# A two-layer graph network on eight cores: node numbers by one-hot products instead of scattered rows, a four-chunk first group, and later epilogues

## The chip, the cores and the metric

One Trainium2 chip. The same program runs on 8 cores at once, each with its own inputs; no core talks to another. The metric is the device time of the slowest core, in microseconds (us).

## The reference

There are 6144 nodes with 128 features, and an adjacency matrix `adj` of 6144 x 6144. The first layer needs the rows of `adj` only at selected nodes, since its gate is one or zero up to rounding; the second needs all of its own rows.

```python
def reference(x, adj, ...):
    # layer L0
    x_norm = layernorm(x, g_in, b_in)
    logits = x_norm @ Wn + bn
    y_soft = softmax(logits + gumbel(u))            # two classes
    y = one_hot(argmax(y_soft)) + y_soft - stop_gradient(y_soft)
    gate = y[:, 1]
    view2 = (adj * gate[:, None] * gate[None, :]) @ x_norm
    fg = sigmoid(concat([x_norm, view2]) @ Wg + bg)
    fused = fg * (x_norm @ W1 + b1) + (1 - fg) * (view2 @ W2 + b2)
    l0 = layernorm(fused + x, g_out, b_out)
    x = layernorm(x + l0)
    # layer L1: hyperbolic linear step on x (per row norms, tanh, artanh), then
    support = adj @ h(x)
    x = layernorm(x + projections_and_relu(support))
```

For the inputs used, 3149 of the 6144 nodes are selected, which is 24.6 tiles of 128 nodes.

## The kernel before

Nodes are cut into 48 tiles of 128 and 12 chunks of 512. Each core rotates the node order so that its own 768 nodes come first. It computes layer L0 for all nodes and the second product for its own 768 rows.

**Front phase.** A loop over the 12 chunks normalizes x (VectorE statistics, ScalarE `normalize`), transposes it (TensorE L1136, ScalarE L661), computes logits (TensorE L1144), gates (VectorE L855 to L861), and multiplies each row by its gate into the tile PICK (ScalarE L671). `rank` (TensorE L1155, L1156) gives each node the number of selected nodes ahead of it; `place` (VectorE L878) turns it into a row number, and GpSimd scatters the rows of PICK there, into `pick_scratch` in DRAM (L527, 48 indirect DMAs of 129 floats a row, the last float being the node's number). When all are written, SyncE reads them back in rank order into XGF (L409, three DMAs) and VectorE copies the last column into the integers NODE (L882). Only then can GpSimd gather rows of `adj` (L555, L554).

**Units.** The large products run in units of 1 MB of `adj`, through a ring A of six slots. A *dense* unit is 4 tiles of chunk 0 of the output, not gathered (L1220, four fp32 products). A *selected* unit holds gathered rows; most are split into two fp32r halves (high by ScalarE L689, low by VectorE L895) and cost three products a tile (L1160, L1162, L1164), some are left whole (L1213). An *own* unit is 768 columns for the second layer (L1190). Chunks 1 to 10 of the output are taken in pairs, 12 units a pair, then chunk 11 alone, 6 units: a gathered row of a pair is 4 KB. Beyond the 24 tiles that are always there, one more tile is gathered to SPARE and multiplied under a branch (L1175).

**Loops.** `work` writes out the list of units, and cuts it into loops c = 2 to 17. Each loop has 6 selected units while they last, two own units where a chunk of the second layer is ready, and three stages of the epilogues of three chunks: *front* (`l0` on TensorE, L1267 to L1269; `tanh`, `fuse`, `stats1`), *late* (`affine`, `stats2`, `x1`; `tr` L1277 and `mx` L1282 on TensorE) and *back* (curvature terms, `k`, `beta`, which write XT by L1056). Tables of numbers (`DVE_FIRST` and others, and `_TAIL` for the loops behind the last product) give each stage's place in a loop of 24 steps; `first_places` scales them to the length of the loop. Chunk q is at its front in loop q+3 (chunk 0 in loop 2), and its own units are multiplied three loops later. Each engine walks the same list of steps in order. `tr` waits for `v1`, the last of the statistics of `fuse`, since both use the same PSUM banks, and `l0` for `sq1`, the last read of the products of `mx`.

Chunk 0's sums come from the dense units; its gate (`gate`, L985) needs them and the row of gates GB. LAG = 4 leaves four of the twelve dense units behind the front loop.

Of the kernel before, what the change touches and what calls it, by code (L numbers as in the profile page):

```python
# [25 lines left out]
F32 = mybir.dt.float32  # L26
# [14 lines left out]
ROW = P + 1  # L41
SURE = 24
SURE_UNITS = SURE // 2
PW = 2 * CW
WHOLE_UNITS = (5, 11)
WHOLE_AT_ONCE = 2
TAIL_OWN = 14
LOOP = 24
LAG = 4
# [20 lines left out]
DVE_FIRST = {"m2m": -2.17, "affine": -0.77, "q": 1.24, "stats2": 2.38, "gate": 3, "curv0": 3.59, "curv1": 6.59,  # L70
# [4 lines left out]
DVE_TAIL = {"gate": -4.14, "affine": 2.02, "m2m": 2.52, "stats2": 2.98, "q": 6.06, "curv0": 7.68, "nm2": 8.76, "fuse": 9,  # L75
# [6 lines left out]
def chunk_at(c, nch):  # L82

    if c == 2:
        return 0
    return c - 3 if 4 <= c <= nch + 2 else None


def group_of(f, nch):

    if f in (0, nch - 1):
        return (f,)
    return (f, f + 1) if f % 2 else (f - 1, f)


def work(nch):
# [4 lines left out]
    for c in range(2, nch + 6):  # L101
        start[c] = len(steps)
        f = c - 1
        mine = []
        if f < nch:
            half_units = SURE_UNITS // 2
            mine = [("selected", f, k + (half_units if f == group_of(f, nch)[-1] and f < nch - 1 else 0)) for k in range(half_units)]
        q = chunk_at(c - 3, nch)
        if q is not None:
            mine = [("own", f, 2 * q + i) for i in (0, 1)] + mine  # L110
        wait = min(TAIL_OWN, LOOP - 2 * len(mine)) if c > nch else 0
# [5 lines left out]
        if c >= nch:  # L117
            steps += [None] * (LOOP - wait - len(mine) * 2)
    start[nch + 6] = len(steps)
# [3 lines left out]
def build(nc, x, panels, single, dense, near, u, w1, b1, w2, b2, wg, bg, wn, bn, g_in, b_in, g_out, b_out, w_hyp, b_hyp, out):  # L123
# [27 lines left out]
    with ExitStack() as ctx:  # L151
# [242 lines left out]
        def _(sp):  # L394
# [57 lines left out]
            for n in range(1, 3):  # L452
                load_a(n)
# [901 lines left out]
```

## Time and profile before

| what | value |
|---|---|
| median of 3 runs | 587.83 us (585.05 to 596.83) |
| the profiled execution, its time | 587.93 us |
| its span on the slowest core (core 4) | 586.2 us |
| spans of the eight cores | 562.8 to 586.2 us |
| granted TensorE clock, mean of core 4 | 0.866 |
| TensorE busy, core 4 | 443.8 us (76%) |
| VectorE busy | 363.8 us (62%) |
| GpSimd busy | 319.2 us (54%) |
| ScalarE busy | 294.1 us (50%) |
| DMA | 128.22 MB, 219 GB/s on average |

The span runs from the first to the last instruction of a core. The time is 1.7 us longer than the span. Busy shares are averages over stages with different limits, so the table alone doesn't tell what a change in one stage is worth.

### The profile page before, as it was taken

To read this page: it belongs to the slowest core of one execution; us is meant where nothing else is said; L and a number is where in the kernel's file an instruction comes from. 1 tells how busy PE (TensorE), PEld (TensorE's weight loads), DVE (VectorE), ACT (ScalarE), POOL (GpSimd) and SP (SyncE) were. 2 spreads that over 40 slices of the span, in tenths; PEclk is the share of its full clock that TensorE was granted. 3 is DMA by queue.
4 is the path that set the end of the run, shared out by engine and by line. 5 is a ranking of instruction groups with operands and counts; after the bars stand their busy time and mean duration, and the time that the engine had idled before them with its cause. 6 is when DMAs were issued, how large, how long until landed. Compare 5 with 4: busy or idle time off the path is not lost.

```text
span 586.2 us, 6227 instructions; the slowest of 8 cores (562.8 to 586.2 us)
## 1 busy us (share of the span) xinstructions
PE 443.8 (76%) x1635; PEld 295.4 (50%) x1635; DVE 363.8 (62%) x1329; ACT 294.1 (50%) x634; POOL 319.2 (54%) x299
## 2 busy tenths in 40 slices
PE   6725989900909848996889699989999886977670
PEld 2514444300507626674566567766777565654440
DVE  3715433003418439784886969796989587787645
ACT  4716442001405543484474756577476645665723
POOL 3536733745326832777356567666777888343202
PEclk9655889965968969898899799989999998978795
DMA  7859999359955873999459987999698956465200
GB/s 208 291 146 199 163 189 289 65 130 280 301 217 147 257 296 92 329 288 321 173 165 291 309 307 225 326 281 352 203 346 251 337 158 173 151 227 171 69 0 27
DMA packets 44105, 128.22 MB, mean 219 GB/s; under 512 B 5808, under 2 KB 14048, under 8 KB 42272
## 3 DMA queue, kind: packets, MB, share of 16 engines
q0 software_dynamic: 21536, 75.27, 39.6%
q1 hardware_dynamic: 20304, 48.65, 30.1%
q10 hardware_dynamic: 2224, 3.83, 2.7%
q8 instruction: 17, 0.28, 0.2%
q14 instruction: 24, 0.20, 0.1%
HBM read 120.47 MB, written 7.26 MB: 218 GB/s over the span
## 4 chain that ended last, share of the span: by engine, by line
DVE 25%; DMA 24%; PE 20%; issue 13%; POOL 10%; ACT 5%; SPq 3%; ACTq 0%; DVEq 0%; POOLq 0%
DVE AL L895 8%; DMA A<-in_panels_dram,NODE 8%; DMA XGF<-pick_scratch 6%; DMA HBC<-in_b_hyp_dram 5%; POOL A L554 4%; DMA SPARE<-in_panels_dram,NODE 4%; POOL A L555 3%; PE PS L1213 3%; PE PS L1160 2%; PE PS L1162 2%; PE PS L1164 2%; PE PS L1175 2%; DVE BS L821 2%; PE PS L1190 2%; POOL p_inv L585 2%
## 5 line engine op out<-in xcount | busy, mean ns | idle before, releaser
L555 POOL DMA_INDIRECT A<-in_panels_dram,NODE x120 | 132.0, 1100 | 109.0 <-PE PS L1213 40.2
L895 DVE TENSOR_TENSOR AL<-A,AH 128x1024 fp32r<-128x1024 f32 x106 | 129.1, 1254 | 30.8 <-ACT AH L689 28.2
L689 ACT ACTIVATE AH<-A 128x1024 fp32r<-128x1024 f32 x106 | 106.7, 1049 | 69.1 <-DMA A<-in_panels_dram,NODE 52.6
L1160 PE MATMUL PS<-AH,XGH 128*128 128x512 f32 x212 | 75.7, 432 | 19.2 <-DVE AL L895 15.9
L1213 PE MATMUL PS<-A,XGF 128*128 128x512 f32 x104 | 51.7, 632 | 29.9 <-DVE GB L985 29.9
L1190 PE MATMUL PS<-A,XT 128*128 128x384 f32 x192 | 68.9, 509 | 3.7 <-DVE XT L1056 3.7
L1162 PE MATMUL PS<-AL,XGH 128*128 128x512 f32 x212 | 70.3, 407 | 0.0
L1164 PE MATMUL PS<-AH,XGL 128*128 128x512 f32 x212 | 69.6, 403 | 0.0
L527 POOL DMA_INDIRECT pick_scratch<-PICK,PLACE x48 | 46.9, 976 | 29.5 <-issue 28.7
L1160 PEld LDWEIGHTS PS<-AH,XGH 128*128 128x128 f32 x212 | 40.2, 197 | 31.6 <-DVE AL L895 16.8
L1190 PEld LDWEIGHTS PS<-A,XT 128*128 128x128 f32 x192 | 38.0, 201 | 30.4 <-issue 10.8
L585 POOL TENSOR_TENSOR r_rs<-r_v,NHALF 128x4 f32<-128x4 f32 x24 | 29.6, 1232 | 43.0 <-DVE r_v L827 42.6
L1213 PEld LDWEIGHTS PS<-A,XGF 128*128 128x128 f32 x104 | 21.4, 206 | 52.6 <-issue 51.6
L1220 PE MATMUL PS<-A,PICK 128*128 128x512 f32 x96 | 47.0, 644 | 0.0
L1162 PEld LDWEIGHTS PS<-AL,XGH 128*128 128x128 f32 x212 | 41.9, 197 | 9.4
L1164 PEld LDWEIGHTS PS<-AH,XGL 128*128 128x128 f32 x212 | 41.4, 195 | 9.5
L554 POOL DMA_INDIRECT A<-in_single_dram,NODE x24 | 28.6, 1190 | 7.1 <-issue 6.5
L882 DVE CAST NODE<-XGF 128x4 int32<-128x4 f32 (+2 forms) x3 | 0.5, 177 | 50.5 <-DMA XGF<-pick_scratch 50.5
L753 ACT ACTIVATE FU<-FU,r_nm,r_rs 128x128 f32<-128x128 f32 x48 | 19.7, 482 | 21.2 <-DVE r_nm L830 21.2
L1220 PEld LDWEIGHTS PS<-A,PICK 128*128 128x128 f32 x96 | 19.5, 212 | 21.3 <-issue 19.8
L585 POOL TENSOR_TENSOR p_inv<-p_n,NHALF 128x8 f32<-128x8 f32 (+1 forms) x14 | 24.2, 1726 | 9.8 <-DVE p_n L971 9.7
L1268 PE MATMUL PS<-RX,XNT 128*128 128x256 f32 x96 | 28.6, 380 | 0.0
(211 smaller groups left out, 750.8 us busy)
## 6 DMA issues: line engine op xcount, KB each, us to landing
A<-in_near_dram SPq DMA_DIRECT2D x24, 768.0 KB
A<-in_dense_dram SPq DMA_DIRECT2D x12, 1024.0 KB
XNT<-xnt_scratch SPq DMA_DIRECT2D x12, 256.0 KB
XR<-in_x_dram SPq DMA_DIRECT2D x12, 256.0 KB
GB<-gate_scratch SPq DMA_DIRECT2D x12, 256.0 KB
XALL<-in_x_dram SPq DMA_DIRECT2D x2, 1024.0 KB, 13.7
A<-in_panels_dram,NODE POOLq DMA_INDIRECT x120
XGF<-pick_scratch SPq DMA_DIRECT2D x1, 1548.0 KB, 34.4
```

Of the source, the lines that this page charges most:

```text
L527: pool.indirect_dma_start(out=pick_dram, out_offset=bass.IndirectOffsetOnAxis(ap=PLACE[:, t:t + 1], axis=0), in_=PICK[:, t, :], in_offset= ...
L554: return pool.indirect_dma_start(out=out, out_offset=None, in_=single, in_offset=rows)
L555: return pool.indirect_dma_start(out=out, out_offset=None, in_=panels, in_offset=rows, element_offset=(GROUP_NUMBER[f] - 1) * N * PW)
L585: g.tensor_tensor(dst, src, NHALF[:, 0:src.shape[-1]], ALU.pow).then_inc(S[done], 1)
L689: a.activation(high(m), loaded(m), ACT.Copy).then_inc(S["hi"], 1)
L895: v.tensor_tensor(low(m), loaded(m), high(m).bitcast(F32), ALU.subtract).then_inc(S["lo"], 1)
L1160: p.matmul(acc, hi, high(m)[:, cols], start=start, stop=False)
L1162: p.matmul(acc, hi, low(m)[:, cols], start=False, stop=False)
L1164: last = p.matmul(acc, lo, high(m)[:, cols], start=False, stop=stop)
L1190: last = p.matmul(PS[:, 2 + i, 0:OW], XT[:, q % 3, blk(t)], loaded(m)[:, i * OW:(i + 1) * OW], start=q == 0 and t == 0, stop=q == NCH - 1 ...
L1213: last = p.matmul(acc, XGF[:, tile, 0:P], A[:, n % RING, h * HW + cols.start:h * HW + cols.stop], start=begin, stop=end)
L1220: last = p.matmul(PS[:, 0, :], PICK[:, BLK * k + t, 0:P], A[:, n % RING, t * CW:(t + 1) * CW], start=first and t == 0, stop=final and t == ...
```

## The change

1. `place` no longer makes a row number. It splits the rank into tile and slot, and builds from them a one-hot matrix HOT (128 x 128 for each of 4 tiles) and two matrices of 48 columns, which hold a node's number in two parts, at the column of its rank's tile. `number` on TensorE sums 8 small products a chunk into PSUM bank 1; the sum is the list of node numbers in rank order. `node_numbers` writes it as NODE (rows of `adj`) and XNODE (rows of the gated x).
2. SyncE stores PICK in its plain order (`store_gated`, 12 DMAs of 256 KB); GpSimd gathers XGF tile by tile with XNODE (`pick_x`, 128 rows of 512 bytes), eight tiles ahead of the units.
3. The chunks are grouped (0), (1, 2, 3, 4), (5, 6), (7, 8), (9, 10), (11). A row of the four-chunk group is 8 KB in a new input, `wide`; the group takes 24 units of one tile in banks 2, 3, 1, 0.
4. LAG is 8: eight dense units stand behind the front loop instead of four.
5. Chunk 0 keeps its place in loops 2 to 4; chunks 1 to 11 are at their front in loop q+4, and own units come from loop 7 on. The wide group has loops 2 to 4 with 8 units each, the pairs loops 5 to 12 with 5 or 4, chunk 11 loops 13 and 14 with 3. The tail tables serve loops 15 to 18. Gate rows have four buffers; `gate` is placed three steps behind the last unit of a group.
6. `tr` waits for `fused` (the first operation of `fuse`, which alone reads PSUM) and not for `v1`; `l0` waits for `mx_read`, since the squares are now taken from the copy HY. The set-up of the bias (`hyp_setup`) moves from chunks 1, 4, 7 of the front loop to 6, 8, 10, and the seven small vector loads move ahead of the first dense unit.

```diff
 def chunk_at(c, nch):
     if c == 2:
         return 0
-    return c - 3 if 4 <= c <= nch + 2 else None
+    return c - SHIFT if SHIFT + 1 <= c <= nch + SHIFT - 1 else None      # SHIFT = 4
...
+GROUPS = ((0,), (1, 2, 3, 4), (5, 6), (7, 8), (9, 10), (11,))
+BANK = {1: 2, 2: 3, 3: 1, 4: 0}
+WHOLE_WIDE = (0, 1, 2, 11, 23)
-LAG = 4
+LAG = 8
+WIDE_UNITS = 8
+PAIR_UNITS = (5, 4, 5, 4, 5, 4, 5, 4)
+SINGLE_UNITS = 3
...
-                v.tensor_tensor(PLACE[:, gate_cols(k)], rank_cells(k), UNSEL[:, gate_cols(k)],
-                                ALU.subtract).then_inc(S["places"], 1)
+                wait_n(dve, "numbered", k - 1)
+                link(v.tensor_scalar(ranks, rank_cells(k), 1.0 / P, 0.5 / P - 0.5, ALU.mult, ALU.add))
+                link(v.tensor_scalar(tile, ranks, ROUND, ROUND, ALU.add, ALU.subtract))
+                v.tensor_tensor(eq, TILES[:, :]..., tile..., ALU.is_equal)               # 4 x 48
+                link(v.scalar_tensor_tensor(out=ranks, in0=tile, scalar=-float(P), in1=rank_cells(k), op0=ALU.mult, op1=ALU.add))
+                v.scalar_tensor_tensor(out=slot, in0=ranks, scalar=1.0, in1=HARD[:, gate_cols(k)], ...).then_inc(S["slots"], 1)
+                dve.wait_ge(S["slots"], k + 1)
+                v.tensor_tensor(HOT[:, k % 2, :, :], SLOTS[:, :]..., slot..., ALU.is_equal)  # 4 x 128
+                v.tensor_tensor(EQT[:, k % 2, :, :], eq, BASE[:, gate_cols(k)]..., ALU.mult)
+                v.tensor_scalar(EQP[:, k % 2, :, :], eq, LANE[:, 0:1], None, ALU.mult).then_inc(S["eq"], 1)
...
+            def number(k):
+                pe.wait_ge(S["eq"], k + 1)
+                for t in range(BLK):
+                    p.matmul(PS[:, 1, 0:NB], HOT[:, k % 2, t, :], EQT[:, k % 2, t, :], start=k == 0 and t == 0, stop=False)
+                    last = p.matmul(PS[:, 1, 0:NB], HOT[:, k % 2, t, :], EQP[:, k % 2, t, :], start=False, stop=...)
+                last.then_inc(S["numbered"], 1)
...
-                for t in range(BLK * k, BLK * (k + 1)):
-                    pool.indirect_dma_start(out=pick_dram, out_offset=..PLACE.., in_=PICK[:, t, :]).then_inc(S["scattered"], 16)
+                        pool.wait_ge(S["nodes"], 1)
+                        pool.wait_ge(S["xg_stored"], 16 * (NCH + 1))
+                        for t in range(X_AHEAD):                                          # 8
+                            pick_x(t, S[f"xg{XSET[t]}"])
...
+                    if g == WIDE and k + X_AHEAD < SURE:
+                        pick_x(k + X_AHEAD, S[f"xg{XSET[k + X_AHEAD]}"])
...
-                if k == 1:
+                if k == 6:
                     act.wait_ge(S["vecs"], 112)
                     a.activation(JUNK[:, 0:P], HB[:, :], ACT.Square, accum_out=hbs[:, 0:1]).then_inc(S["hb_sq"], 1)
```

The order of VectorE's instructions in the front loop, from the logits of one chunk to the statistics of another. Before:

```order
L846 TENSOR_TENSOR LG<-PS,U 128x8
L848 TENSOR_TENSOR TOP<-LG 128x4
L849 TENSOR_TENSOR LG<-LG,TOP 128x8
L878 TENSOR_TENSOR PLACE<-PS,UNSEL 128x4
L821 BN_STATS BS<-XALL 128x6 x4
```

The same stretch of VectorE in the changed kernel:

```order
L935 TENSOR_TENSOR LG<-LG,TOP 128x8
L963 TENSOR_SCALAR RANKS<-PS 128x4
L964 TENSOR_SCALAR TILE<-RANKS 128x4
L965 TENSOR_TENSOR EQ<-TILES,TILE 128x192
L967 SCALAR_TENSOR_TENSOR RANKS<-TILE,PS 128x4
L968 SCALAR_TENSOR_TENSOR INSIDE<-RANKS,HARD 128x4
L971 TENSOR_TENSOR HOT<-SLOTS,INSIDE 128x512
L973 TENSOR_TENSOR EQT<-EQ,BASE 128x192
L975 TENSOR_SCALAR EQP<-EQ,LANE 128x192
L907 BN_STATS BS<-XALL 128x6 x4
```

Eight instructions stand where one stood, in each of the 12 passes.

GpSimd from the end of the front phase to the first gathered rows of `adj`, before (L518 is a small power for the statistics, L580 the load of the count):

```order
L518 TENSOR_TENSOR RSP<-VP,NHALF 128x4
L527 DMA pick_scratch<-PICK,PLACE 6144x129 x24
L580 TENSOR_LOAD COUNT
L580 ISA x2
L555 DMA A<-in_panels_dram,NODE 128x1024 x14
```

And in the changed kernel, from the last of the set-up of the bias:

```order
L596 TENSOR_TENSOR HBC<-HBC,hbs 128x1
L656 TENSOR_LOAD COUNT
L656 ISA x2
L606 DMA XGF<-xg_scratch,XNODE 128x128 x8
L601 DMA A<-in_wide_dram,NODE 128x2048
L606 DMA XGF<-xg_scratch,XNODE 128x128
L601 DMA A<-in_wide_dram,NODE 128x2048
```

The scatters are gone from GpSimd's queue; eight gathers of x stand ahead of the first gather of `adj`, and one beside each of the next sixteen.

TensorE from the last front product to the first selected unit, before:

```order
L1253 MATMUL PS<-HBC,WH 128x1
L1293 TENSOR_LOAD COUNT
L1293 ISA x2
L1220 MATMUL PS<-A,PICK 128x512 x16
L1213 MATMUL PS<-A,XGF 128x512 x2
L1267 MATMUL PS<-BP,ones 128x384
```

And in the changed kernel:

```order
L1377 MATMUL PS<-HBC,WH 128x1
L1417 TENSOR_LOAD COUNT
L1417 ISA x2
L1341 MATMUL PS<-A,PICK 128x512 x32
L1334 MATMUL PS<-A,XGF 128x512 x2
L1391 MATMUL PS<-BP,ones 128x384
```

Thirty-two dense products stand between the ranks and the first selected product, where sixteen stood.

## Rows read from the trace of the kernel before

**Rows 1.** Stages of core 4: length, busy of PE, PEld, DVE, ACT, POOL, clock, DMA share, GB/s.

```profile
0.00:98.40 98.40, 68.21 (x247) 39.05 (x248) 44.36 (x298) 46.70 (x130) 46.83 (x66) 0.76 0.87 208
116.30:146.10 29.80, 0.00 (x0) 0.00 (x0) 4.68 (x9) 3.34 (x6) 14.52 (x15) 0.59 0.75 198
146.10:219.00 72.90, 50.14 (x164) 32.32 (x164) 31.99 (x62) 31.27 (x48) 33.77 (x29) 0.82 0.76 247
283.00:347.30 64.30, 55.46 (x221) 40.22 (x222) 51.09 (x158) 36.95 (x76) 36.39 (x31) 0.95 0.77 251
347.30:409.20 61.90, 59.24 (x237) 42.81 (x237) 52.08 (x160) 41.75 (x82) 41.84 (x35) 0.97 0.90 287
511.80:562.90 51.10, 36.66 (x121) 23.27 (x121) 37.91 (x206) 30.06 (x86) 15.46 (x13) 0.83 0.39 134
```

**Rows 2.** The same view of two longer or shorter stretches.

```profile
219.00:511.80 292.80, 264.60 (x1038) 189.42 (x1038) 234.23 (x695) 175.20 (x340) 190.69 (x159) 0.95 0.79 254
420.00:440.00 20.00, 19.77 (x86) 14.49 (x85) 17.98 (x61) 12.97 (x30) 16.00 (x13) 1.00 1.01 334
```

**Rows 3.** Timeline, front loop: start, length, what, idle before.

```profile
46.26 0.31 ACT L694 ACTIVATE JUNK<-HB 128x128 bf16<-128x128 f32 x1 [15.15 <-DMA HBC<-in_b_hyp_dram]
19.10 0.21 PE L1155 MATMUL PS<-HARDB,TRI 128*128 128x4 bf16 x1
25.41 0.16 DVE L878 TENSOR_TENSOR PLACE<-PS,UNSEL 128x4 int32<-128x4 f32 x1 [0.46 <-PE PS L1156]
29.96 0.16 DVE L878 TENSOR_TENSOR PLACE<-PS,UNSEL 128x4 int32<-128x4 f32 x1 [0.54 <-PE PS L1156]
57.12 5.12 PE L1220 MATMUL PS<-A,PICK 128*128 128x512 f32 x8
63.60 3.60 PE L1220 MATMUL PS<-A,PICK 128*128 128x512 f32 x8
```

**Rows 4.** Timeline between the ranks and the first selected product.

```profile
125.45 0.17 DVE L882 CAST NODE<-XGF 128x4 int32<-128x4 f32 x1 [26.65 <-DMA XGF<-pick_scratch]
146.13 1.19 PE L1213 MATMUL PS<-A,XGF 128*128 128x512 f32 x1 [29.87 <-DVE GB L985]
```

**Rows 5.** DMA issues: size, us to landing.

```profile
XGF<-pick_scratch SPq DMA_DIRECT2D x1, 1548.0 KB, 34.4
XGF<-pick_scratch SPq DMA_DIRECT2D x1, 1290.0 KB, 12.7
```

**Rows 6.** Timeline of TensorE: parts of a split unit, a pair of own units, an epilogue.

```profile
481.20 0.39 PE L1160 MATMUL PS<-AH,XGH 128*128 128x512 f32 x1
489.89 0.40 PE L1164 MATMUL PS<-AH,XGL 128*128 128x512 f32 x1
562.87 5.40 PE L1190 MATMUL PS<-A,XT 128*128 128x384 f32 x16 [1.48 <-DVE XT L1056]
472.52 0.34 PE L1267 MATMUL PS<-BP,ones 128*128 128x384 bf16 x1 [0.47 <-issue]
476.64 4.04 PE L1190 MATMUL PS<-A,XT 128*128 128x384 f32 x12
194.72 0.60 PE L1277 MATMUL PS<-IW,X 128*128 128x128 f32 x4
196.00 1.16 PE L1282 MATMUL PS<-RM,X1T 128*128 128x129 f32 x8 [0.69 <-ACT X1T L765]
```

**Rows 7.** Lines of VectorE and GpSimd, 347.3 to 409.2: busy, mean ns, idle before.

```profile
L895 DVE TENSOR_TENSOR AL<-A,AH 128x1024 fp32r<-128x1024 f32 x20 | 23.6, 1217 | 3.3 <-ACT AH L689 3.2
L998 DVE SCALAR_TENSOR_TENSOR FU<-FU,SUMS 128x512 f32<-128x512 f32 x2 | 1.4, 693 | 0.1
L555 POOL DMA_INDIRECT A<-in_panels_dram,NODE x24 | 26.4, 1100 | 17.7 <-PE PS L1190 6.1 <-PE PS L1213 5.9 <-issue 4.5
```

**Rows 8.** What TensorE waited for: us, times, longest.

```profile
PE PS L1277 <- DVE r_v L827: 14.6, 7, 5.5
PE PS L1175 <- DMA SPARE<-in_panels_dram,NODE: 8.0, 2, 6.9
```

More of the change, by code:

```diff
@@ L100, in work @@
     steps = list(range(2 * nch))
-    for c in range(2, nch + 6):
-        start[c] = len(steps)
[L103 to L108, printed above, removed]
+    coming = []
+    for g in range(1, len(GROUPS)):
+        count = SURE * len(GROUPS[g]) // BLK
+        coming += [("selected", g, k) for k in range(count)]
+    share = {c: WIDE_UNITS for c in (2, 3, 4)}
+    share.update({5 + i: count for i, count in enumerate(PAIR_UNITS)})
+    share.update({13: SINGLE_UNITS, 14: SINGLE_UNITS})
+    for c in range(2, LAST_C + 1):
+        start[c] = len(steps)
+        mine, coming = coming[:share.get(c, 0)], coming[share.get(c, 0):]
+        q = own_at(c, nch)
         if q is not None:
-            mine = [("own", f, 2 * q + i) for i in (0, 1)] + mine
-        wait = min(TAIL_OWN, LOOP - 2 * len(mine)) if c > nch else 0
+            mine = [("own", c, 2 * q + i) for i in (0, 1)] + mine
+        wait = TAIL_OWN if c > 14 else 0
         steps += [None] * wait
@@ L148, in build @@
         same = [UNITS[i] for i in range(n % RING, n + 1, RING) if (UNITS[i][0] == "selected") == (t[0] == "selected")]
-        LOADS[n] = sum(4 // len(GROUP[f]) if kind == "selected" else 1 for kind, f, k in same)
+        LOADS[n] = sum(BLK // len(GROUPS[g]) if kind == "selected" else 1 for kind, g, k in same)
     with ExitStack() as ctx:
@@ L379, in first_places @@
             return out
+        SPLIT_X = {2 * (FIRST[WIDE] + BLK * k) - 2: k for k in range(SURE // BLK)}
         def places(table, tail):
@@ L870, in gate_end @@
                 v.tensor_copy(BEFOREB[:, upto], BEFORE[:, upto]).then_inc(S["hard"], 1)
-                v.scalar_tensor_tensor(out=UNSEL[:, gate_cols(k)], in0=hard, scalar=1.0, in1=BACK[:, gate_cols(k)],
-                                       op0=ALU.subtract, op1=ALU.mult).then_inc(S["back"], 1)
             def place(k):
+                ranks, tile, slot = RANKS[:, k % 2, :], TILE[:, k % 2, :], INSIDE[:, k % 2, :]
+                eq = EQ[:, k % 2, :, :]
                 dve.wait_ge(S["rank"], k + 1)
-                dve.wait_ge(S["back"], k + 1)
@@ new lines, in place @@
+                v.tensor_tensor(eq, TILES[:, :].rearrange("p (o a) -> p o a", o=1).to_broadcast([P, BLK, NB]),
+                                tile.rearrange("p (b o) -> p b o", o=1).to_broadcast([P, BLK, NB]), ALU.is_equal)
+                link(v.scalar_tensor_tensor(out=ranks, in0=tile, scalar=-float(P), in1=rank_cells(k), op0=ALU.mult, op1=ALU.add))
+                v.scalar_tensor_tensor(out=slot, in0=ranks, scalar=1.0, in1=HARD[:, gate_cols(k)], op0=ALU.add,
+                                       op1=ALU.mult).then_inc(S["slots"], 1)
```

401 lines of the change are left out of this document (243 added, 158 removed).

## The prediction, made before the changed kernel had run

> **What bounds the kernel now.** I read the stages first, by the windows of core 4, the slowest. Four things show [rows 1, 2]. The front loop ends at 98.4 us, with TensorE 68 us busy. From 116.3 to 146.1 TensorE does nothing at all: the scattered rows are being written and read back. The first pair of chunks then takes 72.9 us, with TensorE 50 us busy. From 219 to 511.8 TensorE is the bound: 264.6 us busy of 292.8, and 59.2 of 61.9 in the fullest pair of loops; VectorE with 52.1 of 61.9 and the DMA with a share of 0.90 stand close behind. The tail, 511.8 to 586.2, is a chain from engine to engine; TensorE is busy 36.7 of its first 51.1 us.
>
> The timeline then tells what the holes are. In the front loop ScalarE stands 15.15 us before L694 for the last of the vector loads, and VectorE and TensorE stand with it [rows 3]. After the loop VectorE waits 26.65 us for the rows to come back, and TensorE 29.87 us for the gate of chunk 0, which itself stands in VectorE's queue behind the node numbers and the six splits of x [rows 4]. So about 45 us are pure waiting in two places; the change touches both.
>
> The prices of TensorE's work, for all that follows [rows 3, 6]. A split unit: 38 starts lie between 481.20 and 489.89, so 0.229 us each, times 12 products = 2.74 us. A whole unit: 3.6 us (8 records). Extra tiles: 1.8 us for a pair, half of that for chunk 11, double for the wide group. Own units: 5.4 us for the two of a chunk. `l0`: 472.52 to 476.64 = 4.1 us. `tr` and `mx`: 0.6 + 1.16, and the ends of both, 2.1 us.
>
> **The front loop.** Removed: the 15 us hole. `hyp_setup` moves to passes 6 to 10 and the vector loads ahead of the first dense unit, so the loads are some 40 us early. Added on VectorE, each pass: HOT has 512 elements, 0.69 us like L998 [rows 7]; EQ, EQT and EQP have 192 each, which between 0.16 us for 4 elements and 0.69 for 512 is about 0.27 each; four small operations, most of them linked, 0.2 each. That is 2.3 us, less 0.2 for PLACE and UNSEL: 2.1. One pass took 29.96 - 25.41 = 4.55 us, of which VectorE waited 0.54 [rows 3]. The new work stands between the rank and the next gates, with nothing to hide it, so a pass takes 4.55 + 2.1 = 6.6 us. The bounds: 5.6 us if half of it falls into waits and faster forms, 7.5 us if the links cost double.
>
> The first rank comes at 19.1; eleven passes of 6.6 us make 72.6. In the last four passes a dense unit stands beside 4 us of other products on TensorE; after passes with little work the granted clock will be low, and a unit takes 5.1 instead of 3.6 us [rows 3], so I add 3 us. Last rank: 95 us, against 98.4. Bounds 86 and 105. `number` adds 8 products of 48 columns a pass, under 1 us, on a TensorE that in passes 0 to 7 has no dense unit; it is hidden there.
>
> A rule of the Trainium skill on the same operations ("VectorE: DVE Perf Modes", the walkthrough of the modes): two results a cycle need 16-bit elements side by side, and a tensor-scalar form can reach four. EQP has such a form; by the page it would be about 0.2 us cheaper a pass, and the front loop 2 us shorter. The trace of before has no such form in this loop.
>
> **From the ranks to the first selected unit.** The node numbers need the last `place` (2.3 us), TensorE's `number` behind one dense unit, and two small operations: 6 us after the last rank, at 101. The stores of PICK are 256 KB each and stand in SyncE's queue behind loads that wait for dense units 0 and 1, which are used in passes 8 and 9; the last store goes out with the last gates and should land by 101. If SyncE is held by a ring slot longer, the gathers shift one for one (bound: 10 us). GpSimd then issues eight gathers of x: 1.10 us and 0.3 between them [rows 7], overlapping a little, 1.26 each, 10 us, so 111. The first slot of the ring is free when dense unit 6 is done, at 110.
>
> Meanwhile TensorE has one dense unit left in the loop and eight behind it, 9 x 3.6 = 32 us: to 128. The first gathered megabyte was asked for at 111, so even with 12 us to land it is there. **The 29.9 us hole is covered**, by four more dense units that were merely moved, and by the gate of chunk 0, which no longer queues behind the node numbers. What is left is 0.7 us for the gate. First selected unit: 128 instead of 146.1. The cover is 5 us thick; beyond that, each us of delay in the nodes costs one.
>
> **The wide group.** TensorE's work: 19 split units x 2.74 = 52.1, 5 whole x 3.6 = 18, extras 3.6, chunk 0's epilogue 6.2: 80 us. The DMA's: 24 gathers of 1.049 MB, 2 for the extra tile, chunk 0's loads, 28.5 MB in all. The best sustained rate of before is 287 GB/s at a share of 0.90, which is 319 at 1.0, and 334 in one full stretch [rows 1, 2]. At 319 it is 89 us, plus the sixteen x gathers of 64 KB beside them at 12.7 / 20 = 0.6 us each [rows 5], 10 us: from 111 to 210. TensorE alone would end at 208. The two are level, so I add 7 us of stalls for a first extra tile (6.9 us in the first group of before [rows 8]) and three gates of 0.69 us ahead of chunk 5: **215 us**. GpSimd issues two gathers a unit, 2.5 us against 3.4: hidden, with 0.9 us to spare. Bounds: 208, if the DMA keeps 334 GB/s and no stall is left; 242, if the x gathers cost what the read-back of 24 tiles cost under load (34.4 us [rows 5]) and the rest comes at 287 GB/s.
>
> The Trainium skill ("DMA: Bandwidth & Descriptors", specifications) puts a core's share of its memory at about 358 GB/s. By that the 28.5 MB take 80 us and this stage is TensorE's at 208; no row here shows so high a rate over 20 us.
>
> **Loops 5 to 14.** TensorE: 30 split pair units 82.2, six whole 21.6, chunk 11's six 17.3, eight chunks' own units 43.2, ten `l0` 41, nine `tr` and `mx` 18.9, extras 6: 230 us. The same prices give 259 us for 219 to 511.8 of before, which took 292.8 [rows 2], a factor of 1.13. Of the 34 us of difference some 9.5 are waits of `tr` for `v1` (14.6 us in all [rows 8], 5.1 of it in the tail), which `fused` takes away. Left is 1.095: 252 us. VectorE, for comparison: a pair of loops has 23.6 us of splits and 27 of epilogues and small things [rows 7, 1], so 13.6 us a chunk; the ten loops need 70 halves x 1.22 = 85, 10 x 13.6 less what two of them lack, gates 8: about 220 us. That is closer to TensorE's 230 than before (234 to 265), so VectorE can't be late often. Bounds: 1.035, the fullest pair's factor, 238 us; 1.19, the factor of the pair before it (54 us of work in 64.3 [rows 1]), 274 us. End of the selected products: 215 + 252 = 467, against 511.8.
>
> **The tail.** At that point the same is left as before at 511.8 (front of chunk 11, late 9 to 11), with one pair of own units less. Of 74.4 us go 5.1 of `tr` waits, since `fused` is sooner; the own units of chunk 7 are partly in TensorE's idle time and bring nothing. 69 us. Bounds 62 and 74.
>
> **Sum.** 95 + 33 + 87 + 252 + 69 = 536 us of span, and 1.7 us around it (587.93 against 586.2; that execution stands at the median of 587.83): **537 us**, 8.6% less. It comes from: hole in the front loop and its passes -3, the hand-over -15 (146.1 to 128), the wide group holding four chunks in 87 us where two took 73, and more of TensorE's work in the same dense loops instead of beside holes.
>
> **Rivals.**
> - *Everything level runs level* (better). The wide group ends at 208, the loops hold 1.035, the tail loses 10 us: 208 + 238 + 64 + 1.7 = 512. For it: TensorE ran 59.2 of 61.9. Against: VectorE at 92% with a link behind most small operations. Chance 0.11.
> - *VectorE bounds the short loops.* The loops hold 1.19, as in loops 6 and 7 of before: 537 + 22 = 559. For it: 220 of 230 us. Against: those loops of before were 80% VectorE, so that wasn't their cause. Chance 0.15.
> - *The DMA bounds the wide group.* It ends at 242: 564. For it: 512-byte rows, the price above. Against: most of them land before TensorE begins. Chance 0.08.
> - *The nodes are late*: SyncE's queue or the ranks push the first gather past its cover by 10 to 15 us, and the hole is only moved: 550. The change would then not do what it says. Chance 0.04.
> - *Slower: the loop length is set by the epilogue's chain and not by its units.* The pairs at 283 and 347 took 64.3 and 61.9 us with 54 and 60 us of TensorE's work [rows 1], so nearly the same for one chunk's epilogue a loop. If a loop can't go below 32.1 us, ten loops take 321 us: 215 + 321 + 69 + 1.7 = 607, slower by 3%. It decides from 30.2 us a loop on, where the sum is 588. Against: loops 15 to 17 of before hold the same stages in about 12 to 17 us each (51.1 us hold the last four [rows 1]). Chance 0.06, and 0.06 for loops between 29 and 31.4 us, within 2%.
>
> **How the numbers follow.** The forecast has 0.50, with its own range 522 to 552. The range must leave out no more than 0.2: it goes from 510, which takes in the better rival, to 566, which takes in the VectorE and DMA rivals; outside are the last rival's two cases and the far bounds. 2% is about what a measurement of this kernel can tell from no change: faster 0.88, same 0.06, slower 0.06.
>
> **What would show it.** In the trace after: passes of the front loop 6 to 7 us apart and no wait of ScalarE for HBC; last rank at 86 to 105; dense products without a gap into the first selected one, at 120 to 135; the DMA share at 1.0 in the wide group and its end at 208 to 225; loops 7 to 12 at 25 to 27 us each; no `tr` wait for `r_v`; 66 to 74 us behind the last selected product. I am wrong if the passes take over 8 us, if TensorE stands over 10 us before the wide group, or if a loop behind it takes 30 us.

## The result, and the profile after

The changed kernel takes 600.69 us (median of 4 runs, 597.66 to 605.33), the kernel before in the same runs 591.46 us (585.05 to 596.83): a ratio of 1.025, 95% interval 1.013 to 1.037. On a second chip it was 1.0445 (1.035 to 1.054); there the changed kernel took 599.16 us, nearly the same, and the kernel before was quicker. So it is slower, by 1.3% at least, where 537 us were forecast. Some executions of every kernel are some per cent longer, often at a lower granted clock on some of the cores, and the ratios in this document leave them out. The profiled execution took 600.88 us, 599.1 of them the span of core 6.

The stages of core 6, in the columns of [rows 1]: length, busy of TensorE, its weight loads, VectorE, ScalarE, GpSimd, granted clock, DMA share, GB/s. The cuts are the last rank, the first selected product, the end of the wide group, the last selected product.

```profile
0.00:94.40 94.40, 59.32 (x294) 39.31 (x295) 63.44 (x362) 46.60 (x130) 16.73 (x38) 0.67 0.62 195
94.40:129.70 35.30, 32.38 (x95) 14.43 (x96) 3.15 (x12) 1.92 (x6) 17.67 (x18) 1.00 0.81 249
129.70:232.20 102.50, 86.14 (x309) 58.20 (x307) 65.08 (x123) 57.36 (x80) 61.79 (x49) 0.93 0.92 306
232.20:526.90 294.70, 240.50 (x916) 168.24 (x916) 207.98 (x664) 155.04 (x314) 167.29 (x136) 0.93 0.65 210
526.90:599.10 72.20, 39.62 (x127) 25.13 (x125) 43.29 (x240) 37.46 (x108) 15.90 (x14) 0.74 0.23 85
```

Against 95, 33, 87, 252 and 69 us in the forecast: the first two stages are within 2.3 us, the tail is 3.2 longer, the wide group 15.5 longer, and loops 5 to 14 are 42.7 longer. The large loss is in the loops. Of their 294.7 us TensorE is busy 240.5, 10 us more than forecast (its own products take 51.4 us where 43.2 were counted), and at rest 54.2, 32 us more than the forecast left. [rows 2] shows 264.6 of 292.8 busy before, for more work. VectorE, with 208 us, and the DMA, with a share of 0.65, are further from being full than before.

What TensorE waited for in the fourth stage, 232.2 to 526.9 us (us in all, times, longest):

```profile
PE PS L1304 <- DVE XT L1149: 27.7, 6, 10.1
PE PS L1262 <- DVE AL L993: 9.9, 7, 2.9
PE PS L1304 <- DMA A<-in_near_dram: 7.5, 1, 7.5
PE PS L1262 <- DVE GB L1202: 3.5, 2, 2.1
```

XT is the end of an epilogue, the operand of the own units (L1304). In the kernel before, TensorE waited this long for it from 219 to 511.8 us:

```profile
PE PS L1190 <- DVE XT L1056: 2.2, 1, 2.2
```

The third line is the other operand of the own units, their columns of `adj`. It is one wait, before the first own unit, and SyncE issues that load at 274.94 us, behind the loads of chunk 0's rows: this operand too is wanted earlier than its queue can bring it. The wait of `tr` for r_v [rows 8] is gone, as the change meant it. The longest XT wait, on the timelines of GpSimd, VectorE and TensorE (start, length, what, idle before):

```profile
463.54 0.95 POOL L601 DMA_INDIRECT A<-in_single_dram,NODE  x1 [0.30 <-issue]
...
471.04 0.95 POOL L601 DMA_INDIRECT A<-in_single_dram,NODE  x1 [0.30 <-issue]
472.00 1.05 POOL L661 TENSOR_TENSOR r_minv<-r_m2m,NHALF 128x4 f32<-128x4 f32 x1
```

```profile
473.08 0.16 DVE L1080 TENSOR_TENSOR r_t<-r_m2m,r_minv 128x4 f32<-128x4 f32 x1 [11.58 <-POOL r_minv L661]
...
474.83 1.14 DVE L1149 SCALAR_TENSOR_TENSOR XT<-HB,r_beta,HY 128x128 f32<-128x128 f32 x4
```

```profile
464.16 1.88 PE L1334 MATMUL PS<-A,XGF 128*128 128x512 f32 x4
476.12 2.90 PE L1304 MATMUL PS<-A,XT 128*128 128x384 f32 x4 [10.08 <-DVE XT L1149]
```

Read it from the bottom. TensorE stands 10.08 us for XT. VectorE writes XT late, not for want of its inputs, but because `q` (L1080) of the *next* chunk stands ahead of it in its queue, and that waits 11.58 us for a power on GpSimd. GpSimd had that power's input from 458.6 us on, but issues gathers one behind another, 1.25 us each; twelve of chunk 11's stand ahead of the power. And the own products behind the wait begin at the low clock: L1304 takes 550 ns on average in these loops, 488 before. GpSimd's queue is held the other way round as well: in these loops it stands 64.3 us for r_v, the input of another power, and gathers are queued behind some of these waits (one goes out at 490.80 us, right behind a wait of 12.32).

The front loop, which did what was forecast: one pass of VectorE.

```profile
51.58 0.16 DVE L963 TENSOR_SCALAR RANKS<-PS 128x4 f32<-128x4 f32 x1 [0.66 <-PE PS L1250]
...
51.98 0.36 DVE L965 TENSOR_TENSOR EQ<-TILES,TILE 128x192 bf16<-128x192 f32 x1
...
52.64 0.69 DVE L971 TENSOR_TENSOR HOT<-SLOTS,INSIDE 128x512 bf16<-128x512 f32 x1
53.25 0.35 DVE L973 TENSOR_TENSOR EQT<-EQ,BASE 128x192 bf16<-128x192 bf16 x1
53.52 0.26 DVE L975 TENSOR_SCALAR EQP<-EQ,LANE 128x192 bf16<-128x192 bf16 x1
53.70 0.86 DVE L907 BATCH_NORM_STATS2 BS<-XALL 128x6 f32<-128x128 f32 x4
...
57.95 0.16 DVE L963 TENSOR_SCALAR RANKS<-PS 128x4 f32<-128x4 f32 x1 [0.67 <-PE PS L1250]
```

57.95 - 51.58 = 6.37 us a pass, against 6.6.

### The profile page after: what moved, and what is told of

Same layout as the page of the kernel before. It is cut to its first block, busy times and chain, and to the rows that moved or that the text cites. A ratio compares the mean times of both kernels' runs of the same rounds, so it can differ in the third digit from the quotient of the medians.

```text
span 599.1 us, 6467 instructions; the slowest of 8 cores (578.7 to 599.1 us)
## 1 busy us (share of the span) xinstructions
PE 458.0 (76%) x1735; PEld 305.3 (51%) x1735; DVE 382.9 (64%) x1401; ACT 298.4 (50%) x636; POOL 279.4 (47%) x255
## 4 chain that ended last, share of the span: by engine, by line
PE 38%; DVE 19%; DMA 17%; POOL 9%; ACT 8%; issue 8%; SPq 0%; DVEq 0%; ACTq 0%; POOLq 0%
PE PS L1304 8%; POOL A L601 5%; DMA XR<-in_x_dram 5%; PE PS L1334 5%; PE PS L1392 4%; DMA A<-in_wide_dram,NODE 4%; PE PS L1393 4%; DMA xnt_scratch<-XNT 3%; PE PS L1341 3%; PE PS L1262 3%; PE PS L1264 2%; DVE BS L907 2%; PE PS L1266 2%; DVE AL L993 2%; DMA A<-in_near_dram 2%
## 5 line engine op out<-in xcount | busy, mean ns | idle before, releaser
L601 POOL DMA_INDIRECT A<-in_panels_dram,NODE x72 | 86.7, 1205 | 60.1 <-PE PS L1334 20.4
L1304 PE MATMUL PS<-A,XT 128*128 128x384 f32 x192 | 75.2, 544 | 36.7 <-DVE XT L1149 29.2
L1304 PEld LDWEIGHTS PS<-A,XT 128*128 128x128 f32 x192 | 39.4, 211 | 64.8 <-issue 38.4
L661 POOL TENSOR_TENSOR r_rs<-r_v,NHALF 128x4 f32<-128x4 f32 x24 | 28.8, 1200 | 72.2 <-DVE r_v L913 72.1
L1341 PE MATMUL PS<-A,PICK 128*128 128x512 f32 x96 | 43.6, 606 | 2.9 <-DMA A<-in_dense_dram 2.9
L601 POOL DMA_INDIRECT A<-in_wide_dram,NODE x24 | 29.8, 1243 | 34.1 <-PE PS L1334 13.7
L1334 PE MATMUL PS<-A,XGF 128*128 128x512 f32 x96 | 45.7, 610 | 0.0
L835 ACT ACTIVATE SUMS<-PS 128x512 f32<-128x512 f32 x12 | 7.2, 597 | 70.4 <-PE PS L1393 70.4
L606 POOL DMA_INDIRECT XGF<-xg_scratch,XNODE x25 | 26.3, 1053 | 24.1 <-DVE NODE L980 16.8
L577 POOL TENSOR_TENSOR RSP<-VP,NHALF 128x4 f32<-128x4 f32 x12 | 12.1, 1008 | 53.9 <-DVE VP L913 49.6
L1392 PE MATMUL PS<-RX,XNT 128*128 128x256 f32 x96 | 33.9, 441 | 0.0
L1393 PE MATMUL PS<-RS,GB 128*128 128x256 f32 x96 | 31.8, 416 | 0.0
```

The source lines that it names most:

```text
L601: return pool.indirect_dma_start(out=out, out_offset=None, in_=source, in_offset=rows, element_offset=offset)
L661: g.tensor_tensor(dst, src, NHALF[:, 0:src.shape[-1]], ALU.pow).then_inc(S[done], 1)
L1304: last = p.matmul(PS[:, 2 + i, 0:OW], XT[:, q % 3, blk(t)], loaded(m)[:, i * OW:(i + 1) * OW], start=q == 0 and t == 0, stop=q == NCH - 1 ...
L1334: last = p.matmul(acc, XGF[:, tile, :], A[:, n % RING, h * HW + cols.start:h * HW + cols.stop], start=begin, stop=end)
L1341: last = p.matmul(PS[:, 0, :], PICK[:, BLK * k + t, :], A[:, n % RING, t * CW:(t + 1) * CW], start=k == 0 and t == 0, stop=k == NCH - 1 an ...
L1392: p.matmul(E[:, t, 0:2 * P], XNT[:, blk(t)], RX[:, :], start=False, stop=False)
```

## Experiments

Each is a few lines off one of the two kernels. The ratios are to the kernel before, run in turns with each on its chip. Its time there was 575.7 us (experiments 1 to 4), 574.1 (5 to 8), 582.1 (9 and 10) and 583.7 (11 and 12), so the ratios are compared and not the times. The first and the last of these are from one chip: from one set of runs to another a ratio can differ by some 1% beyond its interval. Stages are read on the slowest core of each profile.

**1. `beta` and `scale` ahead of the next chunk's `q`.**

```diff
-DVE_FIRST ... "k": 24.2, "beta": 26.3}
-ACT_FIRST ... "ln": 24.2, "scale": 26.2}
+DVE_FIRST ... "k": 24.2, "beta": 24.9}
+ACT_FIRST ... "ln": 24.2, "scale": 24.8}
```

> The changed kernel with the last two steps of a chunk's epilogue, `beta` on VectorE and `scale` on ScalarE, moved from 26.3 and 26.2 to 24.9 and 24.8 twenty-fourths of a loop, so that in VectorE's order they stand ahead of `q` of the next chunk, which waits for GpSimd. If the short loops are held by XT coming late behind `q` (TensorE stood 27.7 us before L1304 for XT in loops 5 to 14), that wait goes nearly away: 15 to 30 us less, 570 to 585 us. If XT is only one of several links of a loop whose whole length is fixed by the chain, another wait takes its place: 0 to 8 us less, 593 to 601. If TensorE's work and the clock set the loops, no change.

Measured: 591.2 us, ratio 1.026 (1.020 to 1.031). TensorE's waits between 231.2 and 515.2 us, the loops of this kernel:

```profile
PE PS L1304 <- DVE XT L1149: 11.4, 5, 2.7
PE PS L1262 <- DVE AL L993: 10.4, 8, 2.9
PE PS L1391 <- DVE GB L1202: 8.6, 1, 8.6
```

The loops last 284.0 us. The long XT waits are gone, 16 us of them; 8.6 us come back as one wait of `l0` for a gate. VectorE still has one wait of 10.2 us for r_minv, only now with the gate behind it and not XT. So the coupling to GpSimd is real and worth some of the loss, and part of it moves to the next thing in the queue. The 570 to 585 us of the first theory didn't come: the ratio lies between the two of the changed kernel itself, so the whole time decides nothing.

**2. Six selected units in a loop.**

```diff
-PAIR_UNITS = (5, 4, 5, 4, 5, 4, 5, 4)
-SINGLE_UNITS = 3
+PAIR_UNITS = (6, 6, 6, 6, 6, 6)
+SINGLE_UNITS = 6
...
-    share.update({13: SINGLE_UNITS, 14: SINGLE_UNITS})
+    share.update({11: SINGLE_UNITS})
...
-PE_TAIL = {"l0": -9.71,
+PE_TAIL = {"l0": -7.9,
```

(and the loops from 12 on use the tables of the tail).

> The changed kernel with its 42 selected units behind the wide group in seven loops of six instead of ten loops of 4.2 (three of the chunks' epilogues move to the loops behind the selected work; `l0` of those loops 1.8 steps later, which the order needs). Theory 1, a loop costs about 32 us whatever units it holds, because the epilogue's chain over the in-order queues sets it: seven loops take 7 x 32.5 = 228 us instead of 295, three more tail loops of 15 to 17 us come on top, 48; together 19 us less, about 580 us. Theory 2, the time goes with the units (DMA, splits on VectorE): the units cost the same 295 us less three chunks' epilogues and own units of TensorE, 3 x 11, and the tail grows by 48: some 15 us more, about 615 us.

Measured: 577.35 us, ratio 1.000 (0.996 to 1.004). Its loops 5 to 11, and all behind them:

```profile
229.50:453.50 224.00, 200.54 (x783) 141.75 (x782) 164.31 (x458) 125.69 (x229) 150.24 (x121) 0.95 0.78 252
453.50:575.00 121.50, 76.40 (x259) 49.33 (x258) 85.20 (x446) 67.18 (x192) 33.61 (x29) 0.81 0.27 94
```

224 / 7 = 32.0 us a loop, and 121.5 in the tail: theory 1 put 228, and 48 on top of 72. The forecast of theory 2, slower, is refuted. But the number agrees with theory 1 for a reason that it doesn't ask for: TensorE is busy 28.6 of each 32.0 us, so these loops are nearly full of work. That short loops could go no lower isn't shown by it. XT costs 2.8 us here: a long loop gives the chain its time. Longer loops alone bring back the time of the kernel before.

**3. Half the bytes in the wide group.**

```diff
-                            last = pick(out, wide, k)
+                            last = pick(A[:, n % RING, 0:PW], panels, k)
```

> The changed kernel with the gathers of the wide group reading rows of 4 KB instead of 8 KB; the second half of each ring slot keeps old data, so chunks 3 and 4 don't get their products of the right rows. All instructions and waits stay. If the wide group (129.7 to 232.2 us, at a DMA share near 1.0) is bound by its bytes, it falls to TensorE's own 80 to 86 us: 15 to 22 us less, 578 to 586 us, and the group ends at 210 to 217. If it is bound by something else (splits on ScalarE, the gates, the number of gathers), it stays within 5 us. In both cases the loops behind it keep their 295 us, as they aren't touched.

Measured: 591.28 us, ratio 1.026 (1.020 to 1.031). The wide group and the loops:

```profile
126.10:219.40 93.30, 81.00 (x306) 55.87 (x305) 64.46 (x123) 56.59 (x80) 63.42 (x49) 0.95 0.67 211
219.40:519.60 300.20, 246.62 (x921) 170.89 (x920) 210.19 (x664) 154.98 (x314) 166.10 (x136) 0.91 0.64 207
```

The group takes 93.3 us instead of 102.5 (and 100.7 on the second chip): 7 to 9 us are bytes, and 12 are left above TensorE's 81 even with half of them. Less than the 15 to 22 expected. The loops take 300.2 us all the same, as in the changed kernel on the second chip, so nothing is handed on from a late wide group to them. Of the 12 us that are left, 8.3 are one wait of TensorE for the extra tile. Experiment 1, on the same chip, had 101.2 us for this group.

**4. The new front on the old loops.** Node numbers, gathers, LAG = 8 and the moved loads, with the pairs, the six units a loop and the waits of before.

```diff
 # the kernel before, with of the change only
+LAG = 8
+X_AHEAD = 8
+            def store_gated(k):
+            def pick_x(tile, done):
+            def place(k):
+            def node_numbers():
+            def number(k):
```

> The kernel before with the new front alone: node numbers by one-hot products, rows stored gated and gathered eight tiles ahead, dense units eight passes behind, vector loads and the bias norm moved. Pairs of chunks, six units a loop, epilogues three loops later, and the waits of `tr` and of the fuse step stay as before. The front ends as in the changed kernel (last rank 94.4, first selected unit near 130 instead of 146), and loops of six units keep their 31 us. If the front is worth what the stages say and the loss of the changed kernel lies in its wide group and short loops, this takes 16 to 40 us off the kernel before: 550 to 575 us. If the changed front costs something later (gathers of x beside the panels), it gains under 10 us.

Measured: 571.39 us, ratio 0.994 (0.988 to 1.001). The first pair of chunks ends at 194.0 us (219 and 212 in two profiles of before), but the loops behind it last 299.5 us, against 283.0 and 292.8 in two profiles of before. Of the 18 to 25 us that the front wins, 3 reach the end, and the interval takes in 1. So both theories have a part: the front does what the stages say, and the old loops give most of it back.

**5 and 6. Both kernels once more, on the chip of experiments 7 and 8.**

> The changed kernel itself once more, beside the same runs of the kernel before as the others of this call, so that what the experiments leave out or add can be read against it on one chip. Both theories expect its ratio of 1.025 again, loops 5 to 14 at 285 to 295 us on the slowest core.

> The kernel before once more, for a profile on the same chip: the stages of its slowest core (first selected product 146 us, last 512 in the first profile) as the measure of the others of this call. No theory expects a change.

Measured: 599.16 us, ratio 1.0445 (1.035 to 1.054), and 571.51 us for one run of the kernel before. The wide group and the loops of the changed kernel, and TensorE's longest wait in them:

```profile
124.80:225.50 100.70, 82.80 (x305) 55.05 (x303) 65.65 (x123) 56.75 (x80) 59.88 (x49) 0.95 0.96 312
225.50:525.70 300.20, 243.20 (x920) 168.23 (x921) 210.29 (x664) 155.37 (x315) 166.22 (x136) 0.92 0.64 208
```

```profile
PE PS L1304 <- DVE XT L1149: 28.8, 6, 9.7
```

This is the yardstick for what follows.

**7. Own units one loop later.** XT has a whole loop to spare. TensorE's order changes, and with it the order of the loads of the ring; every stage of the epilogues keeps its loop.

```diff
-LAST_C = 18
-FIRST_OWN = 7
+LAST_C = 19
+FIRST_OWN = 8
...
-    q = chunk_at(c - 3, nch)
+    q = chunk_at(c - 4, nch)
```

> The changed kernel with the own units of a chunk one loop later (own units of chunk q in loop q+8 instead of q+7, chunk 0's in loop 8), so that TensorE never stands before XT at the head of a loop; nothing else is moved. In the changed kernel TensorE stood 27.7 us for XT in loops 5 to 14 and ran at a low clock for a while behind each stop. Theory A, XT at the end of the chain is what stretches the short loops: 25 to 35 us less, 0.965 to 0.98 of the kernel before. Theory B, the chain over ScalarE's, VectorE's and GpSimd's queues has a length of its own and XT is only where TensorE happens to meet it: another wait (`AL`, `tr`, `l0` before its gate) takes its place and under 10 us are won, 1.01 to 1.025 of the kernel before.

Measured: 578.34 us, ratio 1.007 (1.004 to 1.011): 21 us less than the changed kernel on the same chip, a little under theory A's 25, and over twice theory B's 10. (By the ratios in the expectation, which assumed 1.025 for the changed kernel, 1.007 lies just under theory B's range and well above theory A's; against the 1.0445 measured beside it, the change is 0.037.)

```profile
128.80:230.00 101.20, 84.94 (x307) 57.97 (x306) 64.92 (x123) 57.21 (x80) 61.58 (x49) 0.93 0.94 313
230.00:501.00 271.00, 230.48 (x902) 161.99 (x901) 209.83 (x664) 155.48 (x314) 165.60 (x136) 0.96 0.68 218
```

```profile
PE PS L1262 <- DVE AL L993: 14.5, 12, 2.9
PE PS L1391 <- DVE GB L1202: 10.6, 1, 10.6
```

The loops fall from 300.2 to 271.0 us with the same selected units. One chunk's own units moved out of them into the tail; the own products alone (L1304), in the loops of the changed kernel on this chip and then here:

```profile
225.50:525.70 300.20, 52.25 (x128) 26.47 (x128) 0.92 0.64 208
230.00:501.00 271.00, 38.97 (x112) 21.67 (x112) 0.96 0.68 218
```

XT is gone from the list, 28.8 us, and so is the load of the first own unit, 7.9 us. TensorE's busy time falls by 12.7 us (243.2 to 230.5): about 6 are the sixteen products that moved, and about 7 the other 112, which take 0.35 us of it each instead of 0.41, with the granted clock of the stage at 0.96 instead of 0.92. The forecast's 230 us counted one chunk's own units more, 5.4 us, so its prices were some 6 us low even where TensorE seldom stops. 10.6 us come back as the wait for a gate, and 4 at AL. `mx` of loops 6 and 13 start at 268.51 and 467.52: 28.4 us a loop, 32.1 before the edit. So no fixed length of the chain held these loops at 32.

**8. The front on the old loops, with the new waits of `tr` and `l0`.**

```diff
-                        pe.wait_ge(S["v1"], front + 1)
+                        pe.wait_ge(S["fused"], front + 1)
...
-                        pe.wait_ge(S["sq1"], back + 1)
+                        pe.wait_ge(S["mx_read"], back + 1)
```

> The kernel with the new front and the old loops, plus the other small part of the change: `tr` waits for `fused`, the first VectorE operation on the products, instead of for `v1`, and `l0` for `mx_read` instead of `sq1`. In the kernel with the new front alone TensorE stood 10.4 us before `tr` for r_v in its loops and 2 to 5 more in the tail. If such a wait is worth its own length in loops of six units, 8 to 14 us less than that kernel, 0.970 to 0.985 of the kernel before. If TensorE's place in the chain is only taken by the next wait, under 3 us, 0.99.

Measured: 570.16 us, ratio 0.995 (0.989 to 1.001), as without them. The kernel before (experiment 6) from its first selected product on, then this one:

```profile
139.90:212.00 72.10, 52.12 (x165) 33.53 (x166) 31.92 (x65) 31.44 (x48) 34.20 (x31) 0.80 0.79 262
212.00:495.00 283.00, 262.38 (x1038) 187.90 (x1038) 231.50 (x692) 174.59 (x340) 191.03 (x158) 0.96 0.79 263
495.00:569.80 74.80, 43.23 (x143) 27.23 (x142) 48.69 (x265) 37.10 (x109) 19.79 (x17) 0.78 0.28 97
```

```profile
128.00:191.00 63.00, 45.44 (x160) 30.15 (x161) 33.35 (x64) 31.51 (x51) 45.79 (x42) 0.91 0.84 276
191.00:488.00 297.00, 265.89 (x1043) 188.40 (x1042) 230.30 (x695) 178.09 (x340) 193.99 (x159) 0.96 0.78 254
488.00:568.70 80.70, 43.57 (x142) 27.64 (x142) 49.79 (x267) 38.92 (x112) 19.79 (x17) 0.77 0.26 90
```

```profile
PE PS L1207 <- DMA SPARE<-in_panels_dram,NODE: 11.5, 2, 10.1
PE PS L1192 <- DVE AL L926: 8.8, 6, 2.4
PE PS L1222 <- DVE XT L1088: 3.5, 2, 3.2
```

A lead of 21 us at the first group's end is 7 at the last selected product and 1 at the end. No wait of `tr` for r_v is left, and the waits for an extra tile, for AL and for XT stand there instead (4.1, 1.8 and 0 in experiment 6). In the tail TensorE waits 6.9 us for XR, against 1.9. In the whole time, what the removed wait was worth can't be told from nothing.

**9. `l0` of chunk 0 later.** On experiment 7.

```diff
                 for event, after in (table if c <= 14 else tail).items():
+                    if table is PE_FIRST and event == "l0" and c == 2:
+                        after += 8
```

> The previous kernel (own units a loop later) with `l0` of chunk 0 five steps later in TensorE's order, behind two and a half units of the wide group instead of half a unit. In the changed kernel it stood at 131.6 to 140.9 us: 3.6 us of waiting for XR and 5.7 us of work at the low clock, while no ring slot came free, and GpSimd issued no gather from 131.4 to 143.1; the DMA share then was 0.66 from 140 to 160 us, in a group that is else at 0.98 to 1.0. If that hole is what the wide group lost against its bytes, its length falls from 101 us to 90 to 95 and the whole by 5 to 10 us, 568 to 573. If the group is bound by its bytes all the same, its end moves by less than 3 us, 575 to 579.

Measured: 581.11 us, ratio 0.999 (0.994 to 1.004). The wide group takes 101.4 us and the loops 271.0, both as in experiment 7, so the place of `l0` alone is not it. The expectation's question stays open here, for the pause in the gathers is still there, from 138.9 to 154.0 us, with another cause; of GpSimd's waits in this stage:

```profile
POOL r_rs L663 <- DVE r_v L915: 9.2, 1, 9.2
```

**10 and 11. `beta` early and GpSimd's power ahead of the gathers.** On experiment 9, with the tables of experiment 1 and

```diff
+                    if table is POOL_FIRST and event == "m2m" and c == 13:
+                        after -= 7
```

> The kernel with `l0` later, and two more moves in the order: `beta` and `scale` at 24.9 and 24.8 as in the first experiment, and in loop 13 GpSimd's power for minv ahead of eight of the twelve gathers of chunk 11 that it stood behind (with own units a loop later VectorE waited 12.3 us for it at 437 to 449 us, with the gates of chunks 9 and 10 queued behind, and TensorE 10.6 us for a gate). If GpSimd's gathers are what holds VectorE there, 6 to 10 us less than the kernel with `l0` later, 560 to 567, and no wait of TensorE for GB over 3 us. If the gates come late anyway, under 3 us.

> The kernel with all four moves again, in more rounds, since its first ratio of 0.988 had a wide interval. All theories expect 0.98 to 0.99 of the kernel before.

Measured: 572.78 us, ratio 0.988 (0.967 to 1.008), and, run again on another chip, 571.74 us, 0.979 (0.974 to 0.984). The second profile:

```profile
130.10:231.80 101.70, 84.08 (x306) 57.21 (x305) 66.17 (x123) 57.03 (x80) 62.76 (x49) 0.93 0.91 307
231.80:495.00 263.20, 230.41 (x904) 161.64 (x903) 210.92 (x664) 155.91 (x314) 167.40 (x136) 0.97 0.71 228
495.00:573.00 78.00, 41.33 (x142) 26.21 (x140) 43.11 (x240) 37.57 (x108) 15.90 (x14) 0.80 0.29 106
```

The loops lose another 7.8 us. In the first profile VectorE's waits for r_minv are 2.3 us in the loops (19.6 in experiment 7), and TensorE's one wait for a gate ahead of `l0` is gone. So GpSimd's queue was what held VectorE, though no run parts the two moves, the power and `beta`. This is faster than the kernel before by 1.6 to 2.6% in the second set; in the first the interval takes in 1. The wide group took 105.4 us in the first profile.

**12. Chunk 0's epilogue one loop later.** On experiment 10, with `l0` back at the loop's head.

```diff
-    if c == 2:
+    if c == 3:
         return 0
...
-                if coming is not None:
+                if coming:
                     load_front(coming)
```

> The kernel with all four moves, but chunk 0's whole epilogue one loop later (loops 3 to 5 instead of 2 to 4) and `l0` back at a loop's head. With `l0` later alone GpSimd again issued no wide gather for 13 to 15 us (130.6 to 145.7), now because its power for r_rs stood there in its queue for VectorE's r_v (9.2 us) with the gathers behind. In this kernel sixteen gathers of the wide group stand ahead of any such power. If it is the pause in the gathers that costs the wide group its 10 to 14 us over the forecast's 87, the group takes 88 to 95 us with a DMA share of 0.95 and more from 140 on, and the whole 5 to 12 us less than with all four moves: a ratio of 0.965 to 0.98. If the group is bound by its bytes, it stays at 101 to 105 us and the ratio at 0.985 to 0.99.

Measured: 570.33 us, ratio 0.978 (0.973 to 0.983), beside the 0.979 of experiment 11.

```profile
132.20:226.20 94.00, 82.05 (x306) 55.35 (x305) 61.64 (x94) 54.31 (x73) 61.37 (x48) 0.98 0.98 329
226.20:489.20 263.00, 232.35 (x904) 163.97 (x904) 216.04 (x693) 158.97 (x321) 166.88 (x137) 0.95 0.71 228
489.20:567.30 78.10, 41.40 (x142) 26.23 (x140) 43.31 (x240) 37.65 (x108) 15.90 (x14) 0.80 0.29 105
```

GpSimd's gathers now come 2 to 4 us apart through 142.9 to 158.9, the DMA share is 0.98 over the group, and it takes 94.0 us instead of 101.7. Two of these 7.7 us are a later start, with more already loaded: its end comes 5.6 us sooner. So the pause was a loss, and with the DMA at 0.98 bytes are the likely rest; no run here halves them without the pause. In the whole time 1.4 us are seen, which the intervals don't tell from nothing.

## Why the prediction was wrong

**The front loop held.** 94.4 us for 95; a pass 6.37 for 6.6. HOT cost 0.69 us, and the three small fields 0.36, 0.35 and 0.26. The step had 0.27 for each, where a straight line between its 0.16 and its 0.69 gives 0.36; but the instructions overlap, the next ones start 0.28, 0.27 and 0.18 us behind, and all eight take 2.1 us, for the forecast's 2.3. So the sum held partly by luck. The Trainium skill ("VectorE: DVE Perf Modes", walkthrough) let EQP be cheaper than the others as a tensor-scalar form on 16-bit data: the trace agrees in the sign only, with 0.26 us for EQP and 0.35 for EQT. Of the 0.2 us a pass that I had worked out from it 0.09 came. One hole I hadn't forecast, ScalarE 8.4 us before L742 at 21 to 30 us for a store of XNT, is made up for by the shorter passes.

**The hand-over held.** First selected product at 129.7 for 128; the 29.9 us hole is covered as the step says, but for 2.9 us in which TensorE waits for dense units to land.

**The wide group, "215 us", failed: it took 102.5 us and not 87.** The step set the DMA at 319 GB/s and let GpSimd's gathers be hidden by their own length, 2.5 us against 3.4. What failed is the second half: a gather also stands behind what GpSimd waits for. From 131.4 to 143.1 us it issued no wide gather, since chunk 0's `l0` kept ring slots from coming free, and with `l0` moved it stood behind a power waiting for VectorE (experiment 9). Without the pause the group takes 94.0 us (experiment 12). The other 7 are probably bytes: 329 GB/s over the group is the rate that the DMA gave at a share of 0.98, and half the bytes took 8 us off the group with the pause in it (experiment 3). The Trainium skill's 358 GB/s for a core ("DMA: Bandwidth & Descriptors", specifications) is not reached over any whole group here; 360 GB/s stood for 20 us of a loop (360 to 380 us).

**"Loops 5 to 14: 252 us" failed, and decided the sign.** The step took TensorE's work, 230 us, and a factor of 1.095 out of loops that had been six units long. The work was 6 us low (experiment 7). The factor wasn't a property of the engines but of the slack that long loops gave the chain. The tables place each stage as a share of a loop; loops of 4 to 5 units squeeze a chain of the same length into less time, and its last link, XT, is due at the head of the next loop. By experiments 5 and 7, about 23 us of the 300 (on that chip) hang on own units that are due too early: 28.8 us of waiting for XT, 7.9 for the other operand and 7 of work at the low clock, less what then waits elsewhere. (29 us left the loops, but 6 of them are own units that moved into the tail; in the whole it is 21.) Another 8 are GpSimd's power behind gathers and what it blocks, with `beta` early beside it (experiment 11). That makes 263 us without chunk 7's own units, and about 269 with them: 17 over the forecast's 252. Some 6 of these are the work; the rest are waits, AL first with 17.5 us in all. GpSimd's own waits for r_v, with gathers behind some of them, stand beside them (69.1 us in experiment 7); whether they make AL late wasn't tried.

**The sub-step on `fused` failed too.** 9.5 us in the loops and 5.1 in the tail were credited to the end of the `tr` waits. The waits went, the time didn't, in loops of six units (experiment 8); in the changed kernel itself it wasn't tried.

**The rival that came nearest was argued down by the wrong row.** "Slower: the loop length is set by the epilogue's chain", 32.1 us a loop and 607 us, had 0.06. `mx` of loops 6 to 13 start at 269.72 and 489.94, 31.5 us a loop, and the time is within 6.5 us of it. I held loops 15 to 17 against it, which run the same stages in 17 us; but there no splits and no gathers stand in the queues between the stages. Its mechanism was only half right: 28.4 us a loop in experiment 7, with each stage kept, is no fixed length. The own units were due too early, and one queue held their operand. Of the others, VectorE as the bound of the short loops is out (208 of 294.7 us busy), and the DMA as the bound of the wide group is at most half of that stage's miss.

**What stays open.** The old loops with the new front are 14 us longer than in the kernel before, in profiles from one chip (297.0 and 283.0). Late extra tiles, 11.5 us of TensorE's waits instead of 4.1, are part; why they come later wasn't tried. Nor does a run tell whether experiment 12's 5.6 us at its group's end are in the whole.

## What to carry to other kernels

When a loop is shortened, the chain that crosses it isn't: list its last link and ask who needs it first and how much time is left, before scaling a factor from longer loops. A wait on an in-order queue costs what stands *behind* it, so look for the small operation that waits for a third engine with the critical one queued after it, and move the order and not the work. Give a late operand a whole loop of slack if a buffer is free for it: three lines here were worth 21 us, 3.5% of the time. A removed wait counts only after asking which comes next.

## What the runs showed of the hardware

Take the cores in pairs (0 and 1, 2 and 3, 4 and 5, 6 and 7). Over the runs of both kernels and all the variants, one core of a pair took 8 to 20 us longer than its neighbour in 87 of 100 cases, and which of the two changes from run to run. In the profiled execution of the changed kernel it was 0, 3, 4 and 6: 599.0, 597.9, 593.8 and 599.1 us against 581.0, 578.7, 583.5 and 580.1. It begins in the front loop. The last rank of core 6, then of its neighbour 7:

```profile
94.39 0.16 PE L1249 MATMUL PS<-HARDB,TRI 128*128 128x4 bf16 x1
```

```profile
88.20 0.16 PE L1249 MATMUL PS<-HARDB,TRI 128*128 128x4 bf16 x1
```

At the first selected product they are 9.6 us apart (129.72 and 120.10), and 18.0 at the last one (525.99 and 508.01). The two run the same program on inputs of one size. That they share something on the way to memory fits this; no run here isolates it. The metric is the slowest core: it was 19.0 us, 3.2%, behind its neighbour here, and 11.8 us, 2.0%, in the profile before. What an even pair would take isn't shown.
